# Attention and experts interleaved on TensorE: values of the preceding block ahead of the scores

### What is the reference?

```python
xn = layernorm(x)
# attention: 16 heads of 64, rotary q and k, causal mask
q, k, v = xn @ Wq.T + bq, xn @ Wk.T + bk, xn @ Wv.T + bv
dots = einsum('bnih,bnjh->bnij', rope(q) * scale, rope(k))
o = einsum('bnij,bnjh->bnih', softmax(where(i < j, -1e5, dots)), v)
attn = o @ Wo.T + bo
# experts: 8, dense, weights below 0.1 dropped and the rest normalised
g = softmax(xn @ gate_w + gate_b); w = g * (g >= 0.1); w = w / sum(w)
moe = sum(w[:, e:e+1] * (xn @ expert_w[e] + expert_b[e]) for e in range(8))
out = x + attn + moe
```

### Which lines change?

In each block from the second on, `values` of block m - 1 is issued ahead of `scores` of block m. The order of work on the other engines is untouched.

```diff
             for m in range(NSLOT):
-                scores(s, m)
                 if m > 0:
                     values(s, m - 1)
+                scores(s, m)
                 for _ in range(FILL):
                     next(fill)
             values(s, NSLOT - 1)
```

### What does the profiler show before the change?

One profiled execution on the slowest core, in us unless ns is written; L12 is line 12 of the kernel. 1 busy time (PEld: TensorE's weight loads), 2 busy tenths in 40 slices (PEclk: granted clock), 3 DMA queues, 4 the chain that ended last, 5 costly groups with the idle time before them and its releaser, 6 DMA issues.

```text
span 2122.0 us, 29482 instructions; the slowest of 8 cores (2087.6 to 2122.0 us)
## 1 busy us (share of the span) xinstructions
PE 1881.2 (89%) x9458; PEld 788.5 (37%) x9458; DVE 879.4 (41%) x1522; ACT 943.7 (44%) x1704; POOL 293.3 (14%) x361
## 2 busy tenths in 40 slices
PE   0569999999998999994558999999998989999979
PEld 0224444444433444442224444444433434444334
DVE  1227844434434434432331488334334434444323
ACT  0332236656655556562222022565565655565400
POOL 1005720101001001000000176001001001011000
PEclk9769999999999999997788999999999999999989
DMA  6233451111226112115433344311211542111333
GB/s 120 67 99 70 102 146 21 31 21 31 41 64 156 21 31 51 21 31 149 111 101 107 109 105 95 110 21 33 39 31 31 139 71 47 25 31 31 73 90 146
DMA packets 60401, 149.59 MB, mean 70 GB/s; under 512 B 14304, under 2 KB 14816, under 8 KB 53856
## 3 DMA queue, kind: packets, MB, share of 16 engines
q0 software_dynamic: 14656, 59.53, 16.1%
q1 hardware_dynamic: 45600, 88.19, 13.8%
HBM read 156.07 MB, written 25.30 MB: 85 GB/s over the span
## 4 chain that ended last, share of the span: by engine, by line
PE 74%; DMA 13%; DVE 5%; issue 4%; ACT 2%; SPq 1%; POOL 1%; DVEq 0%; ACTq 0%; POOLq 0%
PE P L327 41%; PE P L403 9%; PE P L370 7%; PE P L350 6%; DMA s_XS<-x 6%; PE P L372 5%; PE P L279 4%; DMA rec<-s_RR 2%; ACT s_XT L711 2%; DMA s_ebx<-ebx 1%; DMA s_Z<-rec 1%; DVE s_st L479 1%; DVE s_st L480 1%; DMA s_kT<-s_R 1%; PE P L302 1%
## 5 line engine op out<-in xcount | busy, mean ns | idle before, releaser
L327 PE MATMUL P<-s_w,s_xnT 128*128 128x512 bf16 x4096 | 955.9, 384 | 39.4 <-DVE s_R L521 39.4
L773 ACT ACTIVATE s_Z<-P,s_negm 128x512 bf16<-128x512 f32 (+3 forms) x1280 | 693.5, 624 | 536.5 <-PE P L350 530.3
L521 DVE SCALAR_TENSOR_TENSOR s_R<-P,s_wcol,s_R 128x512 f32<-128x512 f32 x512 | 383.2, 750 | 609.5 <-PE P L327 609.0
L327 PEld LDWEIGHTS P<-s_w,s_xnT 128*128 128x128 bf16 x4096 | 401.4, 99 | 514.9 <-issue 65.9
L370 PE MATMUL P<-s_Z,s_vh 128*65 128x512 bf16 (+3 forms) x640 | 224.9, 357 | 13.2 <-issue 7.6
L403 PE MATMUL P<-s_xnT,s_w 128*128 128x512 bf16 x1024 | 226.5, 379 | 4.4 <-DVE s_R L601 3.5
L372 PE MATMUL P<-s_Z,s_vh 128*128 128x512 bf16 (+3 forms) x640 | 215.0, 347 | 0.0
L266 PE MATMUL P<-s_idb,s_XT 128*128 128x128 bf16 x256 | 27.8, 275 | 171.8 <-ACT s_XT L711 171.8
L806 POOL DMA_DIRECT2D s_RS<-s_Z x128 | 68.9, 543 | 780.1 <-DVE s_Z L533 778.6
L350 PE MATMUL P<-s_qo,s_kT 64*128 64x512 bf16 (+3 forms) x1280 | 173.3, 349 | 2.0 <-DVE s_aug L657 2.0
L403 PEld LDWEIGHTS P<-s_xnT,s_w 128*128 128x128 bf16 x1024 | 97.6, 98 | 131.1 <-issue 18.3
(11 more groups left out here) (81 smaller groups left out, 965.6 us busy)
## 6 DMA issues: line engine op xcount, KB each, us to landing
s_w<-wex POOLq DMA_DIRECT2D x36, 1024.0 KB, 9.5
s_XS<-x SPq DMA_DIRECT2D x32, 512.0 KB, 3.7
s_R<-x SPq DMA_DIRECT2D x64, 256.0 KB, 5.9
s_w<-wqk POOLq DMA_DIRECT2D x8, 1024.0 KB, 11.0
s_kT<-s_R SPq DMA_DIRECT2D x128, 64.0 KB, 2.0
s_qo<-s_R SPq DMA_DIRECT2D x128, 64.0 KB, 2.0
s_Z<-rec POOLq DMA_DIRECT2D x32, 256.0 KB, 4.1
part<-s_R SPq DMA_DIRECT2D x32, 256.0 KB, 4.4
```

Of the source, the lines that this page charges most:

```text
L327: mm = t.matmul(bank[:, 0:512], src[:, fc * L + tt * 128: fc * L + (tt + 1) * 128], wsl[:, fc * 512:(fc + 1) * 512], start=(fc == 0 and e ...
L521: v.scalar_tensor_tensor(a, bank[:, 0:512], wcol[:, tt * 8 + e: tt * 8 + e + 1], a, op0=ALU.mult, op1=ALU.add).then_inc(s_ac, 1)
L773: a = sc.activation(pt(m, kp, h)[:, off:512], P[2 + kp * 2 + h][:, off:512], AF.Exp, bias=negm[:, c:c + 1])
```

### How fast was the old version?

| | before |
|---|---|
| time, median of 3 runs | 2118.83 us (2114.41 to 2396.08) |
| profiled execution: its time, its span | 2123.53 us, 2122.0 us |
| spans of the eight cores | 2087.6 to 2122.0 us |
| PE busy (matmul) | 1881.2 us, 89% |
| ACT busy, DVE busy | 943.7 us (44%), 879.4 us (41%) |
| PE busy and granted clock, 700 to 800 us | 98.89 of 100 us, 1.00 |
| PE idle before L370, both sequences | 13.2 us |

### What did the forecast say?

The prediction took TensorE to bound the interleaved stage (busy 98.89 of 100 us). Terms of 58, 8 and 5 us made about 70 us slower, 2119 + 70 = 2189; it predicted 2187 us, range 2150 to 2215, slower 0.80.

### Faster or slower?

New time over old: 1.0295, so slower.

The change makes the kernel slower: the ratio to the kernel before is 1.0295 (95% interval 1.0247 to 1.0343).

What follows compares the result with a forecast made beforehand.

Steps and rivals of the forecast that it cites:

- Nothing waits in an ordinary block, and nothing is gained.: Ordinary interleaved blocks: exponentials end at 2.91 us, before the new 3.22 us deadline of the values, so no gain.
- The copies don't fit: 4.43 us against 3.22, 1.2 us of standing.: Change of window: exponentials 2.91, copies 1.19 and weight load 0.33 us exceed the 3.22 us deadline; TensorE stands about 1.2 us.
- ScalarE might take the copies between the exponentials: Change of window: copies start between exponentials' ends and finish sooner; alternative route to 35 us, 2154 us; within 2% 0.17.
- The sum of 58 + 8 + 5 us: Interleaved stage: 58 us at changes into windows 1 to 3, 8 at first windows, 5 for masks; about 70 us slower.
- The main term: Changes into windows 1 to 3, 8 pairs in 2 sequences: 48 changes of about 1.2 us standing, 58 us.
- The allowance of 5 us for late masks: Diagonal blocks: VectorE's second mask, behind an expert addition, may be late; 5 us in all, net of replaced value waits.
- The way to the other side, standstills absorbed by waits of the experts for VectorE: New standstills fall where experts already wait for VectorE (39.4 us before L327), leaving 35 us, 2154 us; within 2% 0.17.

### Why was the prediction right?

The forecast was a slower kernel, 2187 us in a range of 2150 to 2215, by some 70 us. The kernel took 2174.91 and 2181.15 us, and the ratio of 1.0295 is 62 us.

**Main cause.** Values first means that the values of a block come due 3.1 us after its scores rather than 4.6. In the first block of a window ScalarE does four exponentials and, behind them, two copies that empty the value banks OA and OB; the first values of the new window may not start before. At one change of window in the trace after they came due 3.13 us after the scores (0.53 for scores, 2.60 for experts) and started after 4.33 (763.40 to 767.73 us). TensorE, which bounds this stage, stands at all 62 changes of window, 64.3 us in the records. With the old order put back in the two blocks around each change the kernel took 1.0021 times the time of before; with the copies put ahead of the exponentials and TensorE's order left changed, most of the loss went as well: the kernel took 2136.62 and 2140.68 us, some 17 us more than before.

**"Nothing waits in an ordinary block, and nothing is gained."** It held: the windows of 4, 6 and 8 blocks grew by about as much as one another (1.09, 1.06 and 1.03 us), and ordinary blocks started 4.09 to 4.10 us apart against 4.11. Apart from the change of window the values wait only in the first diagonal block of a window, 0.14 us for a mask.

**"The copies don't fit: 4.43 us against 3.22, 1.2 us of standing."** Measured were 4.33 against 3.13, 1.20 us. Both times were forecast 0.1 us too long, and their difference was right. That ScalarE might take the copies between the exponentials, which the prediction held possible, did not happen. The Trainium skill, page "PSUM — Partial Sum Buffer", section "Engine vs sequencer instructions", says that ScalarE's queue is strictly first in, first out; this trace agrees, since the copies, whose banks were finished soon after 763.25 us, started at 766.19, as the last of the four exponentials ended.

**The sum of 58 + 8 + 5 us.** The main term was right: 48 changes into windows 1 to 3, 1.20 us of standing each, are 58 us. For the first window of a pair the prediction allowed 0.5 us at 16 changes, since the values there waited a little already; measured were 0.70 us net at 14 changes (a sequence has 7, not 8), 10 us in place of 8. The allowance of 5 us for late masks, net of the old waits, had the wrong sign. The masks do come late in each of the 48 windows, and the values wait 0.14 us for them, but at each of these changes the values had waited 0.2 us already, start to start (7.6 us in 47 waits in the records before), and ordinary blocks became some 0.01 us shorter. So the 48 windows grew by 51 us net, not by 58, and the sum by the trace is 61 us instead of 71.

**The way to the other side, standstills absorbed by waits of the experts for VectorE.** It hardly took place. These waits fell from a mean of 30.6 us over the eight cores to 26.0, by 5 us, where this way reckoned with up to 39.4. On most cores they are a handful of long waits (6 of up to 10.5 us on the core of the profile page) and stand apart from the changes of window. That this is why they took up so little of the 62 short ones is likely but was not tested.

### What carries over to other kernels?

To reorder work on the engine that bounds a stage, write down for each block when its inputs come due before and after, and add up the other engine's queue in its own order. A schedule that fits in the ordinary block can fail in the block in which the other engine has an extra job, and there the job's place in that queue counts for more than the engine's busy share, which was 44% here. If a wait of this kind is found, the cheap test is to move the extra job ahead in its queue: here that gave back about three quarters of the loss, with the two copies no shorter than before.

### What was not expected of the hardware?

The idle time in the records understates the standing time. At the change of window from 763 to 768 us in the kernel after, the records give 1.03 us of idle time before the values, while start to start the values came 1.20 us later than in the block behind it: a matmul of 512 columns is shown with a length of 0.38 us, but such matmuls follow one another every 0.22 us, so about 0.16 us of each gap is covered by the modelled end of the matmul before. The Trainium skill, page "Perfetto Trace Analysis", section "Tensor Engine Instruction (MATMUL, LD_WEIGHTS)", says that the end of a TensorE record is estimated, not observed; the trace agrees to the extent of these 0.16 us. A wait shorter than that leaves no gap at all: the 0.14 us for which the values stand before a late mask in the kernel after are in no list of waits, and only the starts of the matmuls show them.

From the end of the last copy to the weight load that it released there were 0.33 us at this change (767.37 to 767.70), over a quarter of the standing time, and 0.42 at the one ahead of it (750.52 to 750.94).
